# Two attention blocks in one launch: a unit's maxima transposed behind the query projection, in the maxima's own PSUM bank

## The chip, the cores and the metric

The kernel runs on one core of a Trainium2 chip. The metric is the device time of one execution in microseconds (us). A core has TensorE (PE in the profile; its weight loads are listed apart as PEld), VectorE (DVE), ScalarE (ACT), GpSimd (POOL) and SyncE (SP), which issues the transfers. TensorE writes its results into the eight banks of PSUM; VectorE and ScalarE read them there.

## What is computed

Eight images of 512 channels and 1024 tokens, in float32, go through two blocks. Cut to what matters:

```python
def block(x, layer):                        # x: [8 images, 512 channels, 1024 tokens]
    xn = group_norm(x, 32 groups) * gamma + beta
    q, k, v = wq @ xn + bq, wk @ xn + bk, wv @ xn + bv      # 8 heads of 64 channels
    for each head:
        scores = scale * q.T @ k                            # [1024, 1024]
        ctx = softmax(scores, axis=keys) @ v
    y = wo @ ctx + bo
    if layer == 0:
        y = layer_norm(y, over the channels) * ln_gamma + ln_beta
    return y + x

out = block(block(x, 0), 1)
```

## The kernel before, in words

**Images and units.** The blocks are run one after the other, each over its 8 images, so the program goes through 16 images in turn (`i`). The attention of an image is cut into 8 units (`u`): a pair of heads and one half (512) of the queries. Heads 0 and 1 of a pair lie on partitions 0 to 63 and 64 to 127. A unit is gone through in four steps (`s`), each with two tiles of 128 keys (`jt`).

**Precision.** Queries and keys are held as two parts each (`q_high` and `q_low`, `k_high` and `k_low`) in a rounded float32 format that PE multiplies in one pass. ScalarE writes the high part from PSUM (`split_q`, L652), VectorE the low part from the same bank (`split_q`, L817). A product of queries and keys is the sum of three matmuls (`products`, L478). A projection (`project`, L393) is 4 x 3 = 12 matmuls of a 128x128 weight by 512 columns; that of the values (`v_tile`, L435) has the same form. The value products (`value_step`, L507) are plain float32 and show two records for each matmul.

**The maxima.** The softmax needs a maximum for each query, and it is taken a unit ahead. `max_step` (L448) multiplies the high parts alone into `max_ps`, two banks, one for each head; VectorE reduces them (`row_max`, L835). There are eight such steps in a unit, two in each step `s`. After the eighth, `both_halves` (L841) writes the negated maxima of the two heads into columns 0 and 64 of `neg_max`. `max_rows` then transposes the four tiles of `neg_max` on PE (L460), so that the maxima stand as rows, and ScalarE copies them into `m_rows` (`take_max`, L658). In the next unit `less_max` (L485) adds these rows to the scores by a matmul with ones, and ScalarE takes the exponential (`exp_step`, L668) out of PSUM into a ring of four buffers `e`.

**Banks.** Of PSUM's eight banks four hold scores, two the maxima (`max_ps`), one the value products (`acc_ps`) and one (`work_ps`) serves whatever comes in turn: the projections of keys and queries, the transposed maxima, the column sums, the statistics of the next image's group norm. Every use of `work_ps` goes through `fill_work`, which waits until the user before has been read.

**The order.** Each engine has its own queue, written out by hand; semaphores tie them together. A `Count` is a semaphore with a fixed number of increments in an image, and `at(i, k)` is its value after `k` of them. On PE a step is: a maxima matmul pair, the scores of two key tiles, a second maxima pair, then in some steps a projection into `work_ps`, and then the value products of the two key tiles before. In the last step (`Q_STEP`, 3) of units 0 to 5 the projection is that of the queries two units on (`q_tile`), and behind the value products `max_rows` ends the step. In unit 6 no queries are left to project; `max_rows` stands there too, for unit 7. The maxima of an image's first unit are made in the tail of the image before, between the output projection's tiles, and use `acc_ps`. ScalarE's queue has in the last step the two exponentials, `split_q` and `take_max` in that order.

**Running sums.** GpSimd adds the exponentials (`sum_step`, L1027 and L1030), which gives the softmax's denominators; they are inverted by VectorE (`invert`, L848), and GpSimd scales the context (L1036).

Of the kernel before, what the change touches and what calls it, by code (L numbers as in the profile page):

```python
# [8 lines left out]
ACT = mybir.ActivationFunctionType  # L9
# [4 lines left out]
HEADS, D = 8, 64  # L14
# [5 lines left out]
UNITS = 2 * PAIRS  # L20
KT = T // P
STEPS = KT // 2
# [13 lines left out]
Q_STEP = 3  # L36
# [47 lines left out]
def attention_blocks(nc, x, out, middle, weights, wv_in, wo_in, columns, rows, constants):  # L84
    with ExitStack() as ctx_:
# [17 lines left out]
        identity, group_mean, ones = consts[:, 0:P], consts[:, P:2 * P], consts[:, 2 * P:2 * P + D]  # L103
# [11 lines left out]
        m_rows = sb("m_rows", [P, 2, HALF], F32R)  # L115
# [100 lines left out]
        def columns_of(tile, n=P):  # L216
            return slice(tile * n, (tile + 1) * n)
# [34 lines left out]

        GROUP_SIZE = (2, CT, PIECES - 2 - CT)

        @block.sync
        def _(sp):
            for n in range(2):
# [112 lines left out]
        def _(pe):  # L370
            work_user = []

            def fill_work(*users):

                for counter, value in work_user:
                    pe.wait_ge(counter.sem, value)
                work_user[:] = users
# [35 lines left out]
            def q_tile(i, layer, u):  # L413
                pe.wait_ge(w_low, PIECES * layer + piece(0, u // 2) + 1)
                if u < 2:
                    pe.wait_ge(exp_done.sem, exp_done.at(i, 0))
                    dst = scores_ps[:, 1 + u, :]
                else:
                    fill_work((q_low_done, q_low_done.at(i, u + 1)))
                    dst = work_ps[:, :]  # L420
                for kt in range(CT):
                    mm = project(dst, 0, u // 2, u % 2, kt)
                mm.then_inc(q_acc.sem, 1)
# [15 lines left out]
            def max_step(i, u, m):  # L439

                half, it = m // QUERY_TILES, m % QUERY_TILES
                if m == 0:
                    pe.wait_ge(q_high_done.sem, q_high_done.at(i, u + 1))
                if it == 0:
                    pe.wait_ge(k_high_done.sem, k_high_done.at(i, 2 * (u // 2) + half + 1))
                pe.wait_ge(max_done.sem, max_done.at(i, MAXES * u + m))
                for head in range(2):
                    mm = pe.matmul(max_ps[:, head, :], q_high[OWN[head], u % 2, columns_of(it)],  # L448
                                   k_high[OWN[head], u // 2 % 2, columns_of(half, HALF)], start=True, stop=True)
                mm.then_inc(max_acc.sem, 1)  # L450

            def max_rows(i, u):
                pe.wait_ge(max_both.sem, max_both.at(i, u + 1))
                if u:
                    fill_work((m_done, m_done.at(i, u + 1)))
                else:
                    pe.wait_ge(ctx_raw.sem, ctx_raw.at(i, 0))
                rows = work_ps if u else acc_ps
                for it in range(QUERY_TILES):
                    mm = pe.transpose(rows[0:D + 1, columns_of(it)], neg_max[:, it, :], identity)  # L460
                mm.then_inc(mt_acc.sem, 1)

            def products(i, layer, u, jt):
# [80 lines left out]
            def body(i, layer, following):  # L544

                more = following is not None
                work_user[:] = [(ln_done, ln_done.at(i if layer == 0 else B, 0)), (l_taken, l_taken.at(i, 0)),
                                (k_low_done, k_low_done.at(i, 1))]
                for u in range(UNITS):
                    last = u == UNITS - 1  # L550
                    for s in range(STEPS):
                        if not last:
                            max_step(i, u + 1, 2 * s)
                        score_step(i, layer, u, s)
                        if not last:
                            max_step(i, u + 1, 2 * s + 1)
                        half = key_half(u, s)
                        if half is not None:
                            k_tile(i, layer, u // 2 + 1, half)
                        if s == Q_STEP and u + 2 < UNITS:  # L560
                            q_tile(i, layer, u + 2)
                        if more and (u, s) == MEANS_AT:
                            group_means(i + 1)
                        if more and (u, s) == VARS_AT:
                            group_vars(i + 1)
                        if s:
                            value_step(i, u, 2 * s - 2)
                            value_step(i, u, 2 * s - 1)
                        elif u:
                            value_step(i, u - 1, KT - 2)  # L570
                            value_step(i, u - 1, KT - 1)
                        if s == SUM_STEP and u:
                            sum_step(i, u - 1)
                        if s == STEPS - 1 and not last:
                            max_rows(i, u + 1)
                if more:
                    k_tile(i + 1, following, 0, 0, first=True)
                value_step(i, UNITS - 1, KT - 2)
                value_step(i, UNITS - 1, KT - 1)
                if more:  # L580
                    k_tile(i + 1, following, 0, 1)
                    q_tile(i + 1, following, 0)
                sum_step(i, UNITS - 1)
                if more:
                    q_tile(i + 1, following, 1)
                for n in range(OUT_TILES):
                    out_tile(i, layer, n, more)
                    if more:
                        max_step(i + 1, 0, n)
                        if n in V_BEHIND:  # L590
                            v_tile(i + 1, following, V_BEHIND[n])
                    if layer == 0 and n >= 1:
                        token_turn(i, n - 1)
                if more:
                    max_rows(i + 1, 0)
                    v_tile(i + 1, following, KT - 1)
                if layer == 0:
                    token_turn(i, OUT_TILES - 1)
# [21 lines left out]
        def _(act):  # L620
# [34 lines left out]
            def take_max(i, u):  # L655
                act.wait_ge(mt_acc.sem, mt_acc.at(i, u + 1))
                act.wait_ge(s_acc.sem, s_acc.at(i, max(KT * (u - 1), 0)))
                nc.scalar.activation(m_rows[0:D + 1, u % 2, :], (work_ps if u else acc_ps)[0:D + 1, :], ACT.Copy).then_inc(m_done.sem, 1)  # L658

            def exp_step(i, u, jt):  # L660
                act.wait_ge(s_acc.sem, s_acc.at(i, KT * u + jt + 1))
# [28 lines left out]
            def body(i, layer, following, swap):  # L690
                more = following is not None
                for u in range(UNITS):
                    for s in range(STEPS):
                        exp_step(i, u, 2 * s)
                        exp_step(i, u, 2 * s + 1)
                        half = key_half(u, s)
                        if half is not None:
                            split_k(i, layer, u // 2 + 1, half)
                        if s == 0 and u:
                            take_context(i, u - 1)  # L700
                        if s == SUM_STEP and u:
                            take_sum(i, u - 1)
                        if s == Q_STEP and u + 2 < UNITS:
                            split_q(i, layer, u + 2)
                        if s == STEPS - 1 and u + 1 < UNITS:
                            take_max(i, u + 1)
                        if swap and (u, s) in SWAP_AT:
                            split_w(1, SWAP_AT.index((u, s)), w_raw[:, :])
                        if more and (u, s) in X_HIGH_AT:
                            ct = X_HIGH_AT.index((u, s))  # L710
                            normalise(i + 1, ct)
                            split_x(i + 1, ct, x_in[:, ct % 2, :])
                if more:
                    split_k(i + 1, following, 0, 0)
                take_context(i, UNITS - 1)
                if more:
                    split_k(i + 1, following, 0, 1)
                    split_q(i + 1, following, 0)
                take_sum(i, UNITS - 1)
                if more:  # L720
                    split_q(i + 1, following, 1)
                if layer == 0:
                    for n in range(OUT_TILES - 1):
                        ln_affine(i, n)
                if more:
                    take_max(i + 1, 0)
                if layer == 0:
                    ln_affine(i, OUT_TILES - 1)
# [395 lines left out]
```

## Time and profile before

| | |
|---|---|
| three runs | 4200.37, 4201.69, 4202.09 us; median 4201.69 us |
| the profiled execution | 4200.79 us, of which 4199.0 us are the profile's span |
| granted TensorE clock, mean | 0.994 of full speed |
| PE busy | 98% of the span |
| DVE, POOL, ACT busy | 59%, 57%, 39% |

A row of the timeline or of the groups is: start (timeline only), length, engine, line of the kernel, operation, output <- inputs, shape, and the count of instructions that it stands for; what stands in brackets is how long the engine was idle before, and what released it. For PE a shape such as `128*64` is the tile of the array that the weights fill. Matmuls overlap, and their ends are modelled, so it is the starts that tell how fast PE gets on.

### The profile page before, as it was taken

To read this page: it belongs to the slowest core of one execution; us is meant where nothing else is said; L and a number is where in the kernel's file an instruction comes from. 1 tells how busy PE (TensorE), PEld (TensorE's weight loads), DVE (VectorE), ACT (ScalarE), POOL (GpSimd) and SP (SyncE) were. 2 spreads that over 40 slices of the span, in tenths; PEclk is the share of its full clock that TensorE was granted. 3 is DMA by queue.
4 is the path that set the end of the run, shared out by engine and by line. 5 is a ranking of instruction groups with operands and counts; after the bars stand their busy time and mean duration, and the time that the engine had idled before them with its cause. 6 is when DMAs were issued, how large, how long until landed. Compare 5 with 4: busy or idle time off the path is not lost.

```text
span 4199.0 us, 60536 instructions
## 1 busy us (share of the span) xinstructions
PE 4109.8 (98%) x21312; PEld 2340.8 (56%) x21312; DVE 2471.8 (59%) x3102; ACT 1639.3 (39%) x2069; POOL 2409.9 (57%) x1162
## 2 busy tenths in 40 slices
PE   8999999999999999999999999999999999999999
PEld 5555555555555555555455555555555555555554
DVE  5665666656666566666666556465564646546554
ACT  3434524345243452434434335143451424424243
POOL 2746827468274582745636558374673736737375
PEclk9999999999999999999999999999999999999999
DMA  2011010110101101011110110101001010010101
GB/s 82 21 33 40 21 51 21 31 42 21 51 21 31 42 21 51 21 31 56 38 58 23 36 36 21 51 21 43 29 21 52 20 56 26 16 51 16 51 1 36
DMA packets 108766, 145.48 MB, mean 35 GB/s; under 512 B 6848, under 2 KB 72512, under 8 KB 108224
## 3 DMA queue, kind: packets, MB, share of 16 engines
q1 hardware_dynamic: 108480, 141.51, 10.7%
q8 instruction: 199, 3.26, 0.3%
q14 instruction: 87, 0.71, 0.1%
HBM read 107.93 MB, written 33.55 MB: 34 GB/s over the span
## 4 chain that ended last, share of the span: by engine, by line
PE 91%; DVE 3%; ACT 2%; issue 2%; POOL 1%; DMA 1%; ACTq 0%; SPq 0%; DVEq 0%; POOLq 0%
PE acc_ps L507 21%; PE scores_ps L478 15%; PE work_ps L393 14%; PE scores_ps L534 11%; PE scores_ps L435 8%; PE max_ps L448 8%; PE scores_ps L485 5%; PE scores_ps L393 3%; PE work_ps L515 3%; PE work_ps L460 2%; DVE xn L802 1%; DVE half_max L835 1%; ACT x_in L638 1%; ACT e L668 1%; PE work_ps L541 1%
## 5 line engine op out<-in xcount | busy, mean ns | idle before, releaser
L1030 POOL TENSOR_TENSOR e_sum<-e_sum,e 128x1024 f32<-128x1024 f32 x768 | 1869.9, 2435 | 338.3 <-ACT e L668 297.0
L835 DVE TENSOR_REDUCE half_max<-max_ps 128x2 f32<-128x1024 f32 x1024 | 1252.6, 1223 | 875.0 <-PE max_ps L448 858.5
L668 ACT ACTIVATE e<-scores_ps 128x1024 f32<-128x1024 f32 x1024 | 997.1, 1022 | 735.7 <-PE scores_ps L485 719.4
L507 PE MATMUL acc_ps<-e,v 128*64 128x512 f32 x4096 | 993.5, 606 | 0.0
L1027 POOL TENSOR_TENSOR e_sum<-e 128x1024 f32<-128x1024 f32 x128 | 306.9, 2397 | 947.1 <-ACT e L668 947.1
L393 PE MATMUL work_ps<-xn,wqk 128*128 128x512 f32 x2496 | 639.2, 404 | 10.0 <-DVE xn L802 9.9
L393 PEld LDWEIGHTS work_ps<-xn,wqk 128*128 128x128 f32 x2496 | 455.1, 189 | 188.0 <-issue 88.6
L448 PE MATMUL max_ps<-k_high,q_high 64*128 64x512 f32 x2048 | 472.0, 456 | 55.0 <-issue 32.6
L507 PEld LDWEIGHTS acc_ps<-e,v 128*64 128x64 f32 x4096 | 248.8, 136 | 466.0 <-issue 442.2
L848 DVE RECIPROCAL inv_sum<-inv_sum 128x128 f32<-128x128 f32 x512 | 450.8, 919 | 59.3 <-ACT inv_sum L680 59.3
L448 PEld LDWEIGHTS max_ps<-k_high,q_high 64*128 64x128 f32 x2048 | 193.1, 184 | 469.1 <-issue 299.2
L478 PE MATMUL scores_ps<-q_high,k_high 64*128 64x512 f32 x2048 | 415.9, 402 | 2.5 <-DVE y_out L886 2.0
L478 PE MATMUL scores_ps<-q_low,k_high 64*128 64x512 f32 x2048 | 410.2, 395 | 0.0
L478 PE MATMUL scores_ps<-q_high,k_low 64*128 64x512 f32 x2048 | 408.2, 394 | 0.0
L435 PE MATMUL scores_ps<-wv,xn 128*128 128x512 f32 x1536 | 388.9, 402 | 0.0
L485 PE MATMUL scores_ps<-m_rows,one_rows 64*128 64x512 f32 x2048 | 386.8, 393 | 0.0
L435 PEld LDWEIGHTS scores_ps<-wv,xn 128*128 128x128 f32 x1536 | 278.4, 188 | 83.7 <-issue 27.6
L686 ACT ACTIVATE y_out<-work_ps,cols 128x128 f32<-128x128 f32 x256 | 96.2, 455 | 376.1 <-PE work_ps L541 376.1
L1042 POOL TENSOR_TENSOR ln_rstd<-ln_var,minus_half 128x1 f32<-128x1 f32 x64 | 35.2, 549 | 359.9 <-DVE ln_var L872 359.9
L1036 POOL TENSOR_TENSOR heads_out<-heads_out,inv_sum 128x512 f32<-128x512 f32 x128 | 180.7, 1411 | 99.7 <-DVE inv_sum L848 99.7
L478 PEld LDWEIGHTS scores_ps<-q_high,k_high 64*128 64x128 f32 x2048 | 195.5, 186 | 72.0 <-ACT e L668 38.1
L534 PE MATMUL scores_ps<-heads_out,wo 128*128 128x512 f32 x512 | 230.7, 595 | 0.0
(88 smaller groups left out, 3087.2 us busy)
## 6 DMA issues: line engine op xcount, KB each, us to landing
x_in<-middle SPq DMA_DIRECT2D x64, 512.0 KB, 3.4
x_in<-in_x SPq DMA_DIRECT2D x56, 512.0 KB, 3.6
x_res<-in_x SPq DMA_DIRECT2D x64, 256.0 KB, 3.0
middle<-y_out SPq DMA_DIRECT2D x64, 256.0 KB, 2.4
x_res<-middle SPq DMA_DIRECT2D x64, 256.0 KB, 3.2
out<-y_out SPq DMA_DIRECT2D x64, 256.0 KB, 2.0
heads_out<-in_x SPq DMA_DIRECT2D x4, 512.0 KB, 7.0
wo<-in_wo SPq DMA_DIRECT2D x2, 1024.0 KB, 8.2
```

The costliest lines, as they stand in the source:

```text
L393: mm = pe.matmul(dst, wqk[:, pair, which, w_part, columns_of(kt)], xn[:, x_part, kt, columns_of(half, HALF)], start=kt == 0 and n == 0, st ...
L435: mm = pe.matmul(scores_ps[:, 2 * (jt % 2), :], xn[:, x_part, kt, columns_of(jt)], wv[:, w_part, kt, :], start=kt == 0 and n == 0, stop=kt ...
L448: mm = pe.matmul(max_ps[:, head, :], q_high[OWN[head], u % 2, columns_of(it)], k_high[OWN[head], u // 2 % 2, columns_of(half, HALF)], star ...
L478: pe.matmul(scores_ps[:, 2 * (jt % 2) + head, :], k_part[OWN[head], pair, keys], q_part[OWN[head], ring, :], start=n == 0, stop=False)
L485: mm = pe.matmul(scores_ps[:, 2 * (jt % 2) + head, :], one_rows[OWN[head], :], m_rows[OWN[head], u % 2, :], start=False, stop=True)
L507: mm = pe.matmul(acc_ps[OWN[head], :], v[:, jt, at:at + D], e[:, jt % RING, head, :], start=jt == 0, stop=jt == KT - 1)
L534: mm = pe.matmul(scores_ps[:, 1 + 2 * (n % 2), :], lhs, rhs, start=kt == 0, stop=kt == CT - 1)
L668: nc.scalar.activation(e[:, jt % RING, :, :], scores_ps[:, 2 * (jt % 2):2 * (jt % 2) + 2, :], ACT.Exp)\
L835: nc.vector.tensor_reduce(half_max[:, half, it, :], max_ps[:, :, :], AX_X, ALU.max, negate=True)\
L848: nc.vector.reciprocal(place, place).then_inc(inv_done.sem, 1)
L1027: nc.gpsimd.tensor_tensor(total, e[:, 0, :, :], new, ALU.add).then_inc(sum_done.sem, 1)
L1030: nc.gpsimd.tensor_tensor(total, total, new, ALU.add).then_inc(sum_done.sem, 1)
```

## The change

`max_rows` of units 1 to 6 is called right behind `q_tile`, in front of the step's value products, and not behind them. For every unit but an image's first, the transposes go into the first bank of `max_ps` and not into `work_ps`, so they no longer go through `fill_work`. The first maxima matmul pair of a unit from the third on (`m == 0 and u > 1`) waits until ScalarE has copied the transposed maxima of the unit before out of that bank. For the last unit, `max_rows` keeps its place behind the value products. ScalarE's `take_max` reads the other bank; the order of its queue stays as it was, though it is written differently.

```diff
+        def rows_ps(u):
+
+            return max_ps[:, 0, :] if u else acc_ps[:, :]
...
             def max_step(i, u, m):
...
                 if m == 0:
                     pe.wait_ge(q_high_done.sem, q_high_done.at(i, u + 1))
+                if m == 0 and u > 1:
+
+                    pe.wait_ge(m_done.sem, m_done.at(i, u))
...
             def max_rows(i, u):
                 pe.wait_ge(max_both.sem, max_both.at(i, u + 1))
-                if u:
-                    fill_work((m_done, m_done.at(i, u + 1)))
-                else:
+                if u == 0:
                     pe.wait_ge(ctx_raw.sem, ctx_raw.at(i, 0))
-                rows = work_ps if u else acc_ps
                 for it in range(QUERY_TILES):
-                    mm = pe.transpose(rows[0:D + 1, columns_of(it)], neg_max[:, it, :], identity)
+                    mm = pe.transpose(rows_ps(u)[0:D + 1, columns_of(it)], neg_max[:, it, :], identity)
                 mm.then_inc(mt_acc.sem, 1)
...
                         if s == Q_STEP and u + 2 < UNITS:
                             q_tile(i, layer, u + 2)
+                            max_rows(i, u + 1)
...
-                        if s == STEPS - 1 and not last:
+                        if s == STEPS - 1 and u == UNITS - 2:
                             max_rows(i, u + 1)
...
             def take_max(i, u):
...
-                nc.scalar.activation(m_rows[0:D + 1, u % 2, :], (work_ps if u else acc_ps)[0:D + 1, :], ACT.Copy).then_inc(m_done.sem, 1)
+                nc.scalar.activation(m_rows[0:D + 1, u % 2, :], rows_ps(u)[0:D + 1, :], ACT.Copy).then_inc(m_done.sem, 1)
...
-                        if s == Q_STEP and u + 2 < UNITS:
-                            split_q(i, layer, u + 2)
                         if s == STEPS - 1 and u + 1 < UNITS:
+                            if u + 2 < UNITS:
+                                split_q(i, layer, u + 2)
                             take_max(i, u + 1)
```

## Rows read from the trace of the kernel before

**Rows 1.** The page: PE's busy time, and the chain that ended last.
```profile
PE 4109.8 (98%) x21312; PEld 2340.8 (56%) x21312; DVE 2471.8 (59%) x3102; ACT 1639.3 (39%) x2069; POOL 2409.9 (57%) x1162
...
PE 91%; DVE 3%; ACT 2%; issue 2%; POOL 1%; DMA 1%; ACTq 0%; SPq 0%; DVEq 0%; POOLq 0%
PE acc_ps L507 21%; PE scores_ps L478 15%; PE work_ps L393 14%; PE scores_ps L534 11%; PE scores_ps L435 8%; PE max_ps L448 8%; PE scores_ps L485 5%; PE scores_ps L393 3%; PE work_ps L515 3%; PE work_ps L460 2%; DVE xn L802 1%; DVE half_max
```

**Rows 2.** Timeline of PE at the end of one unit's fourth step.
```profile
973.26 3.02 PE L393 MATMUL work_ps<-xn,wqk 128*128 128x512 f32 x12
976.21 1.94 PE L507 MATMUL acc_ps<-e,v 128*64 128x512 f32 x8
978.08 0.65 PE L460 MATMUL work_ps<-consts,neg_max 128*65 128x128 f32 x4
978.66 0.50 PE L448 MATMUL max_ps<-k_high,q_high 64*128 64x512 f32 x2
```

**Rows 3.** Timeline of PE: the first and the last of 96 such places.
```profile
84.26 3.02 PE L393 MATMUL work_ps<-xn,wqk 128*128 128x512 f32 x12
...
89.08 0.65 PE L460 MATMUL work_ps<-consts,neg_max 128*65 128x128 f32 x4
...
4118.18 3.03 PE L393 MATMUL work_ps<-xn,wqk 128*128 128x512 f32 x12
...
4123.00 0.65 PE L460 MATMUL work_ps<-consts,neg_max 128*65 128x128 f32 x4
```

**Rows 4.** Timeline of PE's weight loads at the place of rows 2.
```profile
976.21 0.20 PEld L507 LDWEIGHTS acc_ps<-e,v 128*64 128x64 f32 x4 [0.35 <-issue]
...
978.07 0.41 PEld L460 LDWEIGHTS work_ps<-consts,neg_max 128*65 128x65 f32 x4 [0.81 <-issue]
```

**Rows 5.** Timeline of VectorE at the place of rows 2.
```profile
974.63 0.17 DVE L841 TENSOR_REDUCE neg_max<-half_max 128x8 f32<-128x16 f32 x1
...
977.03 0.75 DVE L817 SCALAR_TENSOR_TENSOR q_low<-work_ps,bqs,q_high 128x512 fp32r<-128x512 f32 x1 [0.56 <-ACT q_high L652]
```

**Rows 6.** Waits of the weight loads: us in total, times, longest us.
```profile
PEld work_ps L460 <- issue: 77.9, 96, 0.8
```

**Rows 7.** Timeline of PE: value products followed by maxima.
```profile
981.50 1.94 PE L507 MATMUL acc_ps<-e,v 128*64 128x512 f32 x8
983.37 0.50 PE L448 MATMUL max_ps<-k_high,q_high 64*128 64x512 f32 x2
```

**Rows 8.** Timeline of PE ahead of an image of layer 1.
```profile
2939.86 3.02 PE L435 MATMUL scores_ps<-wv,xn 128*128 128x512 f32 x12
2942.72 0.60 PE L460 MATMUL acc_ps<-consts,neg_max 128*65 128x128 f32 x4
2943.07 0.71 PE L435 MATMUL scores_ps<-wv,xn 128*128 128x512 f32 x2
```

**Rows 9.** Timeline of PE ahead of the first image.
```profile
60.43 3.03 PE L435 MATMUL scores_ps<-wv,xn 128*128 128x512 f32 x12
63.30 0.60 PE L460 MATMUL acc_ps<-consts,neg_max 128*65 128x128 f32 x4
63.83 0.50 PE L448 MATMUL max_ps<-k_high,q_high 64*128 64x512 f32 x2
```

**Rows 10.** Timeline of PE's weight loads at the place of rows 9.
```profile
63.07 0.59 PEld L460 LDWEIGHTS acc_ps<-consts,neg_max 128*65 128x65 f32 x4
```

**Rows 11.** Timeline of ScalarE at the place of rows 2.
```profile
972.27 1.97 ACT L668 ACTIVATE e<-scores_ps 128x1024 f32<-128x1024 f32 x2 [2.63 <-PE scores_ps L485]
976.32 0.69 ACT L652 ACTIVATE q_high<-work_ps,bqs 128x512 fp32r<-128x512 f32 x1 [2.07 <-PE work_ps L393]
978.76 0.59 ACT L658 ACTIVATE m_rows<-work_ps 65x512 fp32r<-65x512 f32 x1 [1.76 <-PE work_ps L460]
980.90 1.02 ACT L668 ACTIVATE e<-scores_ps 128x1024 f32<-128x1024 f32 x1 [1.55 <-PE scores_ps L485]
```

**Rows 12.** Timeline of GpSimd at the start of the seventh unit's sums.
```profile
1005.59 2.40 POOL L1027 TENSOR_TENSOR e_sum<-e 128x1024 f32<-128x1024 f32 x1 [2.59 <-ACT e L668]
```

## The prediction

> **What bounds the kernel now.** I read the page first for the engine that sets the end, then the waits of TensorE's weight loads, then the timeline around one unit's end on TensorE, ScalarE and VectorE, then the same place in the other images. TensorE (PE) is busy 98% of the span and 91% of the chain that ended last is PE work, the value products (L507) first [rows 1]. So a microsecond counts only if it leaves PE's own queue, and what the other engines do counts only where PE waits for them.
>
> The place is the end of a unit's fourth step. Its order today is: the projection of the queries for the unit after next (L393, 12 matmuls), two value steps (L507, 8 records), four transposes of the maxima (L460), and then the first maxima matmul of the next unit (L448). In the image that I read they start at 973.26, 976.21, 978.08 and 978.66 [rows 2]. So the projection takes 2.95 us up to the values, the values 1.87 us up to the transposes, the transposes 0.58 us up to the maxima: 5.40 us from one end to the other. The reader should see that this is one pattern and not one case: 8 units less the last two give 6 such places in an image, 96 in 16 images, and I looked at the starts of all 96; the first and the last of them have the same distance of 4.82 us from projection to transposes [rows 3]. The 448 transposes into work_ps are 112 groups of four; the other 16 belong to the seventh unit, which projects no queries and whose transposes the change leaves where they are.
>
> Is there a wait in front of the transposes that the change could remove? They wait for work_ps, which the projection filled and which VectorE's split (L817) releases last. That split ends at 977.03 + 0.75 = 977.78, and the transposes' first weight load starts at 978.07 [rows 4, 5]: released 0.29 us early. The waits agree: the weight loads of L460 stood idle 96 times for "issue" and never for the split, at most 0.8 us each [rows 6]. That 0.8 us is the weight loader idling while the value products still stream: where the values are followed directly by the maxima, with no transposes, the next start is also 1.87 us after the values' start [rows 7]. So **no semaphore stall is removed**. What is left to gain is only the price of a different neighbour on PE.
>
> **The change part by part.**
>
> *The wait for work_ps at the transposes* (96 times) goes, and with it the hold of the maxima on that bank. It was met 0.29 us early: worth nothing. The next user of work_ps comes behind the next unit's first scores, whose exponential starts at 980.90 [rows 11], more than 3 us after the split: nothing there either.
>
> *The four transposes leave their place between values and maxima.* The distance from transposes to maxima was 0.58 us [rows 2], and from values to the next matmul it is 1.87 us with transposes behind them [rows 2] and 1.87 us with maxima behind them [rows 7]. So taking them out saves 0.58 us.
>
> *They are put between the projection and the values.* This costs two terms. (a) Projection to transposes: no row has L393 in front of L460, but the value projection L435 is the same form (12 matmuls of 128*128, 512 columns), and it stands in front of L460 before layer 1's images and before the first image. There the distance is 2.86 and 2.87 us [rows 8, 9] against 2.95 us in front of the values: 0.09 us less. The reason is in the weight loads: the transposes' first load starts at 63.07, 0.23 us before their first matmul, while the projection still streams [rows 9, 10]; in front of the values the load starts with the matmul, at 976.21, after 0.35 us idle [rows 4]. (b) Transposes to values: no row has L460 in front of L507. From L460 to the 64-row maxima it takes 0.53 us when the load was early [rows 9], and to a 128*128 matmul 0.35 us [rows 8]. The values are 128*64, so a change of tile shape stands behind the transposes, as with the maxima. I take 0.53; the bounds are 0.35 and the old 0.58.
>
> *Sum.* Afterwards: 2.86 + 0.53 + 1.87 = 5.26 us against 5.40, so 0.14 us saved at each place, 96 x 0.14 = 13.4 us (with 2.87 it is 12.5; I go on with 13). Bounds: with 0.35 in (b) it is 5.08 us, 0.32 saved, 31 us; if the new neighbours cost what the old ones did (2.95 + 0.58 + 1.87) nothing is saved.
>
> The Trainium skill ("TensorE: Matmul & The Clock Gate", Part 2, "What happens when you issue a matmul") says that PE pulls weight loads ahead of matmuls in flight. Taken for every load, that would have hidden the transposes' loads behind the value products too, and the move would be worth nothing. By the rows it holds behind a 128*128 projection [rows 10] and not behind the values, where load and matmul start together [rows 2, 4]; hence 13 us by the rows and 0 by the rule.
>
> *The new wait.* The transposes now fill max_ps, so the next unit's first maxima matmul (m = 0) must wait until ScalarE has copied them (L658). Behind that wait on PE stands everything of the next unit. When is the copy done? The projection's start is the same, 973.26; the transposes start at 973.26 + 2.86 = 976.12. Today the copy starts 978.76 - 978.08 = 0.68 us after the transposes [rows 2, 11], so at 976.80 at the earliest. In front of it ScalarE has the query split (L652), 976.32 to 977.01 [rows 11], so the copy runs from about 977.02 to 977.61. The maxima matmul now wants to start at 973.26 + 5.26 = 978.52. A release 0.29 us early cost nothing today, so the copy has until 978.23: it is ready 0.6 us before that. ScalarE stood idle 2.07 us before the query split here [rows 11], and between 2.07 and 2.16 us at all 96. Cost: nothing; cover: the value products, 1.87 us. Without the cover it would be up to about 1.5 us at each place.
>
> *The wait of the transposes for the maxima's reduction* (L841) now comes earlier. The reduction ends at 974.63 + 0.17 = 974.80 [rows 5], the transposes want 976.12: 1.32 us of slack, the projection being the cover. Nothing.
>
> *What is late next.* The two value steps end 0.44 us later relative to the projection. The next exponential reuses their buffers, but it starts only behind the next unit's scores, at 980.90 today [rows 11], more than 2 us later. The subtraction of the maxima (L485) gets m_rows earlier, where it did not wait before. No DMA is issued by anything that moves, and the queues of SP and GpSimd are not passed. GpSimd starts the seventh unit's sums after 2.59 us of idleness, waiting for the exponential [rows 12]; so what the first six units save is not given back to it.
>
> **The rivals.**
>
> *A, the sum above:* 0.09 us (with 0.58 in (b)) to 0.22 us (half-way to the 0.32) saved at each place, 8.6 to 21 us.
>
> *B, the change does not do what it does here:* the transposes cost the same in front of the values as behind them, because the values' first load has to wait for the transposes as the transposes had to for the values. Speaks for it: no row shows L460 followed by L507. Against it: the row before the first image, where a change of shape behind early loads costs 0.53 and not 0.58 [rows 9], and the 0.09 of term (a). Time: 0 to 8 us saved.
>
> *C, more is hidden:* the values' loads behind the transposes as cheap as those of a 128*128 projection (0.35): 31 us saved, 4171. Against it: the values' loads were nowhere early.
>
> *D, slower: the new wait.* One mechanism: ScalarE's copy is late for the maxima. It decides once the copy ends after about 978.23, 0.6 us later than worked out. If one exponential (about 1 us, half of the 1.97 us for two [rows 11]) stood in front of the query split, the copy would end near 978.63, the maxima would start at 978.92 instead of 978.52, 0.40 lost and 0.14 gained: 96 x 0.26 = 25 us slower, 4227. For it: PE is the bound, so nothing hides it, and a bank shared by two uses ties PE to ScalarE. Against it: the 2.07 us of idleness at all 96 places. The Trainium skill ("PSUM — Partial Sum Buffer", summary of rules) advises to read PSUM while matmuls run from a different bank than the one they write; the next maxima go to the bank being read, so this rule speaks for D. By the rows, the value products into another bank cover the copy, so it is worth nothing here.
>
> **How the numbers follow.** Chances: A 0.72, B 0.14, C 0.06, D 0.08. The profiled execution took 4200.79 us, 1.79 more than its span, and the median of the three runs is 4201.69, 0.90 above it. 4200.79 - 13 = 4187.8, and against the median 4188.7; I predict 4188.5. Case A alone reaches from 4180 to 4193. For 8 in 10, I take all of A and the better half of B: 4179 to 4197, leaving out C, D and the rest of B, about 0.2. About 0.2% (8.4 us) is what a measurement of this kernel can tell from no change. Faster by more than that: A but for its lowest edge, and C: 0.77. Within it: B and that edge: 0.15. Slower: D: 0.08.
>
> **What the changed profile would show.** Right: L460 stands between L393 and L507, its first weight load before its first matmul, L393 to L460 2.86 us; L460 to L507 0.53; from the projection's start to the maxima 5.26 us, at all 96 places; the copy L658 directly behind L652, more than 0.8 us before the maxima; no wait of L448 for L658. B shows as 0.58 or more from L460 to L507, C as 0.35, D as weight loads of L448 waiting for m_rows. The prediction is wrong if the values' start moves by more than 0.58 us or if time turns up elsewhere, such as in the image's tail, where ScalarE and VectorE stand on the chain.

## The result, and the profile after

The changed kernel takes 4184.55 us (median of 6 runs, 4181.05 to 4187.48) against 4200.57 us of the kernel before (6 runs, 4197.15 to 4202.09, the three above among them). The ratio is 0.9964, with a 95% interval from 0.9952 to 0.9976: 16 us faster, between 10 and 20. The profiled execution took 4187.48 us, its span is 4185.7 us, 13.3 us shorter than before.

The page's line of busy times, against the first of [rows 1]:

```profile
PE 4094.3 (98%) x21312; PEld 2350.0 (56%) x21312; DVE 2474.1 (59%) x3102; ACT 1629.4 (39%) x2069; POOL 2411.1 (58%) x1162
```

PE has the same 21312 matmuls and is busy 15.5 us less; it is still the bound. The lines of the kernel have moved: the projection is L397, the maxima matmuls L455, the transposes L464, the value products L511, ScalarE's copy L663. The timeline of PE in the changed kernel, at the place that answers to [rows 2]:

```profile
970.09 3.03 PE L397 MATMUL work_ps<-xn,wqk 128*128 128x512 f32 x12
972.96 0.60 PE L464 MATMUL max_ps<-consts,neg_max 128*65 128x128 f32 x4
973.49 1.94 PE L511 MATMUL acc_ps<-e,v 128*64 128x512 f32 x8
975.36 0.50 PE L455 MATMUL max_ps<-k_high,q_high 64*128 64x512 f32 x2
```

The starts are 2.87, 0.53 and 1.87 us apart, 5.27 us from the projection to the maxima, where [rows 2] give 2.95, 1.87 and 0.58, 5.40 us. It is one pattern again: from the projection to the maxima all 96 places take 5.26 to 5.30 us, and took 5.40 or 5.41 before.

The weight loads at this place, to be held against [rows 4]:

```profile
972.73 0.59 PEld L464 LDWEIGHTS max_ps<-consts,neg_max 128*65 128x65 f32 x4
973.49 0.20 PEld L511 LDWEIGHTS acc_ps<-e,v 128*64 128x64 f32 x4 [0.17 <-issue]
...
975.35 0.19 PEld L455 LDWEIGHTS max_ps<-k_high,q_high 64*128 64x128 f32 x2 [0.81 <-issue]
```

The transposes' first load now starts 0.23 us before their first matmul and has no idle time in front of it; before, it started with the matmul. The loads of the values and of the maxima start with their matmuls, as before. ScalarE at the same place, the answer to [rows 11]:

```profile
973.16 0.69 ACT L657 ACTIVATE q_high<-work_ps,bqs 128x512 fp32r<-128x512 f32 x1 [2.08 <-PE work_ps L397]
973.74 0.58 ACT L663 ACTIVATE m_rows<-max_ps 65x512 fp32r<-65x512 f32 x1
977.59 1.02 ACT L673 ACTIVATE e<-scores_ps 128x1024 f32<-128x1024 f32 x1 [3.26 <-PE scores_ps L489]
```

The copy follows the query split at once and ends at 974.32, 1.03 us before the maxima.

**Where the time went.** Added up over the 96 places, projection to maxima takes 518.47 us before and 505.43 us after: 13.0 us, 0.136 us at each.

A second gain lies outside the places, in the image that loads the second block's weights. In the fourth step of its units 0 to 3, ScalarE's queue has a piece of the new weights (L626) right behind the copy of the maxima. VectorE's part of that piece (L758) waits for ScalarE's, and the row maxima behind it in VectorE's queue then come late for PE. The first of these four steps, before and then after:

```profile
1925.59 0.59 ACT L658 ACTIVATE m_rows<-work_ps 65x512 fp32r<-65x512 f32 x1 [1.76 <-PE work_ps L460]
1926.73 0.69 DVE L758 SCALAR_TENSOR_TENSOR wqk<-w_raw,wqk 128x512 fp32r<-128x512 f32 x1 [2.12 <-ACT wqk L626]
1928.62 0.50 PE L448 MATMUL max_ps<-k_high,q_high 64*128 64x512 f32 x2 [0.77 <-DVE half_max L835]
```

```profile
1921.42 0.58 ACT L663 ACTIVATE m_rows<-max_ps 65x512 fp32r<-65x512 f32 x1
1922.55 0.71 DVE L763 SCALAR_TENSOR_TENSOR wqk<-w_raw,wqk 128x512 fp32r<-128x512 f32 x1 [0.25 <-ACT wqk L631]
1925.21 0.40 PE L455 MATMUL max_ps<-k_high,q_high 64*128 64x512 f32 x2
```

An earlier copy makes an earlier piece, and PE's wait of 0.77 us is gone. Of the eleven profiles of this study, the three whose transposes stand behind the values and in work_ps have this wait four times; the other eight don't have it. From the first maxima matmul behind each of these four places to the next value product it is 1.05 us less after the change; behind the third, a later wait for VectorE grows from 1.62 to 2.43 us and takes 0.8 us back. That is 3.4 us net, and 16.4 with the places.

The rest differs too, but no run shows that the change does it. The stretch of this image from the first of its six places to the last, without the places themselves, went from 113.9 to 105.9 us, and 4.6 of these 8.0 us go with TensorE's granted clock: before, its mean was 0.94 and 0.85 in the last two of the five gaps between places, with 10.2 us at the lower level of 1.2 GHz; after, it was 1.00. The other nine profiles have 3.4 to 6.8 us at 1.2 GHz in this image, at either place of the transposes. The 15 tails between images (last place of one to first place of the next) add up to 1979 us before and 1987 us after; in the five other profiles whose tails hold the same instructions they lie between, at 1982 in the one with a single idle copy, which is as fast as the change. Outside that image and the tails, nothing between the places moved by more than 0.1 us in an image.

### The profile page after: what moved, and what is told of

The parts are those of the page before. It is cut to its first block, busy times and chain, and to the rows that moved or that the text cites. A ratio compares the mean times of both kernels' runs of the same rounds, so it can differ in the third digit from the quotient of the medians.

```text
span 4185.7 us, 60436 instructions
## 1 busy us (share of the span) xinstructions
PE 4094.3 (98%) x21312; PEld 2350.0 (56%) x21312; DVE 2474.1 (59%) x3102; ACT 1629.4 (39%) x2069; POOL 2411.1 (58%) x1162
## 4 chain that ended last, share of the span: by engine, by line
PE 91%; DVE 3%; ACT 2%; issue 2%; DMA 1%; POOL 1%; SPq 0%; ACTq 0%; DVEq 0%; POOLq 0%
PE acc_ps L511 21%; PE scores_ps L482 15%; PE work_ps L397 14%; PE scores_ps L538 11%; PE scores_ps L439 8%; PE max_ps L455 8%; PE scores_ps L489 5%; PE scores_ps L397 3%; PE work_ps L519 3%; PE max_ps L464 1%; DVE xn L807 1%; DVE half_max L840 1%; ACT x_in L643 1%; ACT e L673 1%; PE work_ps L545 1%
## 5 line engine op out<-in xcount | busy, mean ns | idle before, releaser
L511 PE MATMUL acc_ps<-e,v 128*64 128x512 f32 x4096 | 991.6, 605 | 0.0
L397 PE MATMUL work_ps<-xn,wqk 128*128 128x512 f32 x2496 | 644.4, 406 | 10.3 <-DVE xn L807 10.3
L397 PEld LDWEIGHTS work_ps<-xn,wqk 128*128 128x128 f32 x2496 | 457.9, 191 | 190.2 <-issue 89.0
L455 PE MATMUL max_ps<-k_high,q_high 64*128 64x512 f32 x2048 | 470.8, 455 | 57.8 <-issue 32.8
L511 PEld LDWEIGHTS acc_ps<-e,v 128*64 128x64 f32 x4096 | 248.3, 136 | 447.8 <-issue 424.1
L455 PEld LDWEIGHTS max_ps<-k_high,q_high 64*128 64x128 f32 x2048 | 193.4, 184 | 530.9 <-issue 359.7
```

The source lines that it names most:

```text
L397: mm = pe.matmul(dst, wqk[:, pair, which, w_part, columns_of(kt)], xn[:, x_part, kt, columns_of(half, HALF)], start=kt == 0 and n == 0, st ...
L511: mm = pe.matmul(acc_ps[OWN[head], :], v[:, jt, at:at + D], e[:, jt % RING, head, :], start=jt == 0, stop=jt == KT - 1)
```

## The experiments

The theory, S: PE pays where neighbours in its queue have different tile shapes. Across a change of shape the next weight load isn't early and the stream breaks; the change removes one such break (128*64 to 128*65, which needs more than 64 columns and so behaves as the 128*128 shape). Rivals: P, it is the neighbour that counts (a projection hides loads, value products don't, whatever the shapes); W, what pays is waits at semaphores (the transposes no longer wait for the query split, and the copy is earlier); B, the bank pays by itself.

**The bank alone.** The changed kernel with the transposes back behind the values:

```diff
                             q_tile(i, layer, u + 2)
-                            max_rows(i, u + 1)
...
-                        if s == STEPS - 1 and u == UNITS - 2:
+                        if s == STEPS - 1 and not last:
                             max_rows(i, u + 1)
```

> The bank alone: the transposes stay behind the value products, but go into the maxima's bank, and the next maxima matmul waits for ScalarE's copy. Theory (only the place pays, and the value products are the cover of the new wait): the copy ends 1.28 us after the transposes' start, as before, so the maxima start about 1.3 to 1.4 us after the transposes and not 0.58: 0.75 to 0.85 us lost at each of 96 places, 72 to 82 us slower than before, about 4277. Rival (the bank pays, since the transposes no longer share work_ps with the query split): as fast as the change, 4185 to 4190.

Measured: 4286.77 us, ratio 1.0209 (1.0189 to 1.0228), 87 us slower. Its timeline of PE, then of ScalarE:

```profile
725.69 3.02 PE L397 MATMUL work_ps<-xn,wqk 128*128 128x512 f32 x12
728.64 1.94 PE L511 MATMUL acc_ps<-e,v 128*64 128x512 f32 x8
730.50 0.65 PE L464 MATMUL max_ps<-consts,neg_max 128*65 128x128 f32 x4
731.98 0.50 PE L455 MATMUL max_ps<-k_high,q_high 64*128 64x512 f32 x2 [0.82 <-issue]
```

```profile
731.19 0.59 ACT L662 ACTIVATE m_rows<-max_ps 65x512 fp32r<-65x512 f32 x1 [1.76 <-PE max_ps L464]
```

From transposes to maxima it is 1.48 us in place of 0.58: the copy ends at 731.78, and PE goes on 0.20 us later. The stretch is 6.285 us, 0.884 more than before, and 96 x 0.884 = 85 us. The bank alone does harm, as the theory says; the loss was 5 us larger than its upper end, because I had left most of those 0.20 us out.

**The place alone.** The kernel before with the transposes moved in front of the values, still in work_ps:

```diff
                             q_tile(i, layer, u + 2)
+                            max_rows(i, u + 1)
...
-                        if s == STEPS - 1 and not last:
+                        if s == STEPS - 1 and u == UNITS - 2:
                             max_rows(i, u + 1)
```

> The place alone: the transposes go in front of the value products but stay in work_ps, and so wait there for VectorE's split of the queries. Theory: the split ended 4.52 us after the projection's start, so the transposes start at about 4.6 and not 2.87 us; the whole stretch is 4.6 + 0.53 + 1.87 = 7.0 us against 5.40 before: 1.6 us lost at each of 96 places, 154 us slower than before, about 4354. Rival (the place pays and the bank is nothing but tidiness): as fast as the change.

Measured: 4361.99 us, ratio 1.0388 (1.0368 to 1.0407), 162 us slower. Its timeline of PE, then of VectorE:

```profile
762.18 3.02 PE L393 MATMUL work_ps<-xn,wqk 128*128 128x512 f32 x12
766.85 0.62 PE L460 MATMUL work_ps<-consts,neg_max 128*65 128x128 f32 x4 [1.66 <-DVE q_low L818]
767.41 1.94 PE L507 MATMUL acc_ps<-e,v 128*64 128x512 f32 x8
769.27 0.50 PE L448 MATMUL max_ps<-k_high,q_high 64*128 64x512 f32 x2
```

```profile
765.96 0.75 DVE L818 SCALAR_TENSOR_TENSOR q_low<-work_ps,bqs,q_high 128x512 fp32r<-128x512 f32 x1 [0.56 <-ACT q_high L653]
```

PE stands 1.66 us until the split has left work_ps. The stretch is 7.10 us, 1.70 more than before, 163 us in all. So neither half of the change pays alone: the new bank is what makes the new place free, and the new place is what gives the new bank's wait its cover: work of PE, here the values, that runs while ScalarE copies.

**Between the value steps.** The changed kernel with the transposes between the two value steps:

```diff
                             q_tile(i, layer, u + 2)
-                            max_rows(i, u + 1)
...
                             value_step(i, u, 2 * s - 2)
+                            if s == Q_STEP and u + 2 < UNITS:
+                                max_rows(i, u + 1)
                             value_step(i, u, 2 * s - 1)
```

> The changed kernel, with the transposes between the two value steps: the tile shape changes twice more than with the change, and the copy still has the second value step as cover. Theory S (each change of shape has its price): 2.95 + 1.01 + 0.58 + 1.01 = 5.55 us for the stretch, where 1.01 is 0.48 + 0.53 for the two pairs of a value step by the starts inside the value products of before; 0.15 us more than before, 0.28 more than the change: about 14 us slower than before, 4215. The copy would end about 0.3 us before the maxima, just in time. Rival (what pays is that the copy is earlier and the wait for the query split is gone): as fast as the change, 4185 to 4190.

Measured: 4213.76 us, ratio 1.0036 (1.0021 to 1.0050), 14 us slower than before.

```profile
949.50 3.02 PE L397 MATMUL work_ps<-xn,wqk 128*128 128x512 f32 x12
952.45 1.08 PE L511 MATMUL acc_ps<-e,v 128*64 128x512 f32 x4
953.46 0.65 PE L464 MATMUL max_ps<-consts,neg_max 128*65 128x128 f32 x4
954.04 1.08 PE L511 MATMUL acc_ps<-e,v 128*64 128x512 f32 x4
955.05 0.50 PE L455 MATMUL max_ps<-k_high,q_high 64*128 64x512 f32 x2
```

2.95 + 1.01 + 0.58 + 1.01 = 5.55 us, as S has it. By the count of changes of shape, 2 give 5.27 us (the change), 3 give 5.40 (before) and 4 give 5.55, about 0.14 us apiece. Here too the transposes don't wait for the query split and the copy is earlier than before, so W falls at the places: the same semaphores, and 14 us lost in place of 16 gained. It holds only in the weight-loading image, whose four waits are gone here too.

**Shape or neighbour: a square of four.** Place (behind or in front of the values) by shape (65 or 64 columns of weights). The Trainium skill ("TensorEngine Tiling (Array Packing)", "Restrictions and Gotchas") lists column tiling and the transposition of float32 as excluding each other, which no run here shows; so all four use plain float32 matmuls by the identity, which give the same rows. With 64 columns the second head's maxima are left out. The edits, on the kernel before and on the changed kernel alike:

```diff
-                    mm = pe.transpose(rows[0:D + 1, columns_of(it)], neg_max[:, it, :], identity)
+                    mm = pe.matmul(rows[0:D + 1, columns_of(it)], neg_max[:, it, 0:D + 1], identity, start=True, stop=True)
```

with `D` for `D + 1`, there and in ScalarE's copy, in the narrow ones.

Old place, wide:

> The kernel before, with the four transposes replaced by plain float32 matmuls by the identity (same result, 65 columns of weights, two records each). It is the base of a square of four: old or new place, 65 or 64 columns of weights. Estimate from the rows of before: a plain record of 128 columns and its load take about 0.11 us, so the four take about 1.0 us where the transposes took 0.58, 0.4 us more at 128 places (112 with the transposes of units 1 to 7, 16 with those of unit 0): about 50 us slower than before, 4250, under every theory. Only the differences inside the square tell the theories apart.

Old place, narrow:

> As the one before it, but with 64 columns of weights in place of 65, so that the tile has the shape 128*64 of the value products that stand in front of it. The second head's maxima are left out (its row stays zero). Theory S (the price is the change of tile shape between neighbours, and the weight load is early only where the shape stays): values to these matmuls loses its price, so it is 0.1 to 0.15 us faster at each of 112 places than the wide one at the old place, 11 to 17 us, and about as fast as the wide one at the new place. Rival P (what counts is the neighbour: the projection's matmuls hide a load, the value products do not): the same time as the wide one at the old place within 4 us.

New place, wide:

> The changed kernel with plain matmuls of 65 columns of weights, 128*128 tiles as the projection in front of them. Theories S and P alike: as the change itself, 0.13 us at each of 96 places faster than the wide one at the old place, about 13 us; the first weight load about 0.2 us before the first matmul.

New place, narrow:

> The changed kernel with plain matmuls of 64 columns of weights: at the new place the change of tile shape now stands between projection and these matmuls, and none between them and the values. The second head's maxima are left out. Theory S: the number of changes of shape is that of the wide one at the new place, so the same time within 5 us, and about the same as the narrow one at the old place; the first weight load is not early behind the projection (2.95 us from projection to it and not 2.87), and from the last of them to the values it is less. Rival P: the load is early behind the projection here too (2.87 us), and it is 10 us or more faster than the narrow one at the old place.

Measured, with the mean of the stretch from projection to maxima over the 96 places:

| | time, us | ratio to before | stretch, us |
|---|---|---|---|
| old place, 65 columns | 4249.06 | 1.0125 (1.0109 to 1.0140) | 5.838 |
| old place, 64 columns | 4239.05 | 1.0092 (1.0077 to 1.0108) | 5.686 |
| new place, 65 columns | 4233.20 | 1.0088 (1.0074 to 1.0102) | 5.701 |
| new place, 64 columns | 4236.76 | 1.0092 (1.0076 to 1.0107) | 5.686 |

One kernel stands out: the wide one at the old place, with three changes of shape between projection and maxima where the other three have two. One column less at the old place gives what the move gives: 0.15 us against 0.14. The medians tell less than the stretches: one column less at the old place is worth 10 us in them, somewhat under the 11 to 17 expected, and the move of the wide ones 16. The move also saves the 3.4 us of waits in the weight-loading image, which the column doesn't. PE's timeline in the wide and in the narrow one at the old place:

```profile
904.07 3.03 PE L393 MATMUL work_ps<-xn,wqk 128*128 128x512 f32 x12
907.03 1.94 PE L507 MATMUL acc_ps<-e,v 128*64 128x512 f32 x8
908.90 1.09 PE L460 MATMUL work_ps<-consts,neg_max 128*65 128x128 f32 x8
909.91 0.50 PE L448 MATMUL max_ps<-k_high,q_high 64*128 64x512 f32 x2
```

```profile
903.18 3.03 PE L393 MATMUL work_ps<-xn,wqk 128*128 128x512 f32 x12
906.14 1.94 PE L507 MATMUL acc_ps<-e,v 128*64 128x512 f32 x8
907.91 1.04 PE L460 MATMUL work_ps<-consts,neg_max 128*64 128x128 f32 x8
908.88 0.50 PE L448 MATMUL max_ps<-k_high,q_high 64*128 64x512 f32 x2
```

Behind the same values, the wide ones start 1.87 us after them and the narrow ones 1.77; from there to the maxima it is 1.01 and 0.97. The weight loads of the narrow ones, at the old and at the new place:

```profile
907.84 0.87 PEld L460 LDWEIGHTS work_ps<-consts,neg_max 128*64 128x64 f32 x8 [0.64 <-issue]
```

```profile
669.96 0.85 PEld L464 LDWEIGHTS max_ps<-consts,neg_max 128*64 128x64 f32 x8 [0.35 <-issue]
```

and of the wide ones, at the old and at the new place:

```profile
908.89 0.85 PEld L460 LDWEIGHTS work_ps<-consts,neg_max 128*65 128x65 f32 x8 [0.81 <-issue]
```

```profile
954.05 1.02 PEld L464 LDWEIGHTS max_ps<-consts,neg_max 128*65 128x65 f32 x8
```

At the old place, behind value products, the narrow load is early (907.84 against 907.91); at the new place, behind the projection, it is not (its first matmul starts at 669.97). The wide ones are the reverse: not early at the old place (908.89 against 908.90), and 0.23 us early at the new one (the first matmul starts at 954.28). So P falls, and S stands. What is shown is the sum of both effects of a change of shape, the late load and the broken stream; they weren't taken apart.

The Trainium skill ("TensorEngine Tiling (Array Packing)", "Tiling Modes", "Key Properties") says: "Changing tiling mode (not just tile) drains the TensorE." This trace agrees, with 0.14 to 0.15 us for each change of shape that is saved or added here.

**The new wait, pushed.** The changed kernel with one or four idle copies on ScalarE behind the projection's end and in front of the query split:

```diff
...
                             if u + 2 < UNITS:
+                                act.wait_ge(q_acc.sem, q_acc.at(i, u + 3))
+                                for k in range(4 * u, 4 * (u + 1)):
+                                    act.wait_ge(idle_done.sem, idle_done.at(i, k))
+                                    nc.scalar.activation(idle[:, :], consts[:, :], ACT.Copy).then_inc(idle_done.sem, 1)
                                 split_q(i, layer, u + 2)
...
```

With one copy, each `4` is a `1`. Left out are the buffer that the idle copies write, their semaphore and a wait for the constants that they read.

One:

> The changed kernel, with one idle copy of 320 columns on ScalarE (about 0.42 us, an estimate from 0.60 us for 512 columns and 1.06 for 1024) between the projection's end and the query split, at all 96 places, so the copy of the maxima is that much later. In the changed kernel the copy ends 1.03 us before the next maxima matmul. Theory (value products cover the new wait with 0.7 us or more to spare): no change against the changed kernel, 0.9964 of before within 0.1%. Rival (the copy is just in time, or a copy that runs beside the value products costs PE something): 10 us or more slower than the changed kernel.

Four:

> The same with four idle copies one behind the other, 1.7 to 1.9 us in all with the semaphores between them. Theory: the copy now ends 0.65 to 0.9 us after the time at which the maxima would start, so PE waits there 0.7 to 1.0 us at each of 96 places: 67 to 96 us slower than the changed kernel, about 4250 to 4280, and the weight loads of the maxima wait for m_rows. Rival (the next unit's first step has slack elsewhere that takes this up): less than 30 us.

Measured: with one, 4184.93 us, ratio 0.9960 (0.9946 to 0.9974), no different from the change. With four, 4292.14 us, ratio 1.0217 (1.0200 to 1.0234), 107 us slower than with one. ScalarE with one, and then with four:

```profile
734.08 0.47 ACT L715 ACTIVATE idle<-consts 128x320 f32<-128x320 f32 x1 [2.16 <-PE work_ps L399]
734.46 0.67 ACT L659 ACTIVATE q_high<-work_ps,bqs 128x512 fp32r<-128x512 f32 x1
735.03 0.58 ACT L665 ACTIVATE m_rows<-max_ps 65x512 fp32r<-65x512 f32 x1
```

```profile
728.35 1.97 ACT L715 ACTIVATE idle<-consts 128x320 f32<-128x320 f32 x4 [2.16 <-PE work_ps L399]
730.23 0.67 ACT L659 ACTIVATE q_high<-work_ps,bqs 128x512 fp32r<-128x512 f32 x1
730.80 0.58 ACT L665 ACTIVATE m_rows<-max_ps 65x512 fp32r<-65x512 f32 x1
```

and PE with one and with four:

```profile
734.33 1.94 PE L513 MATMUL acc_ps<-e,v 128*64 128x512 f32 x8
736.20 0.50 PE L457 MATMUL max_ps<-k_high,q_high 64*128 64x512 f32 x2
```

```profile
728.60 1.94 PE L513 MATMUL acc_ps<-e,v 128*64 128x512 f32 x8
731.57 0.50 PE L457 MATMUL max_ps<-k_high,q_high 64*128 64x512 f32 x2 [1.04 <-ACT q_high L659]
```

With one, the copy ends at 735.61, 0.59 us before the maxima, and the values keep their 1.87 us. With four it ends at 731.38, the maxima start 0.19 us later, and the values are followed after 2.97 us: 1.10 us lost at this place and 104 us over all 96. The bracket names the instruction before the copy; the time shows that the copy is meant. The loss lies above the 67 to 96 us expected, since the idle copies took 1.97 us and the release 0.19. So the wait is real, and it is free in the change only because the values take longer than the copy.

## Why the prediction was right

- **No stall is removed.** Right at the 96 places: W would have made the version between the value steps as fast as the change; it was 14 us slower than before. Missed in one image: four waits of PE for VectorE went, 3.4 us net, since the copy is earlier. The prediction looked for a wait in front of the transposes, and not for one that hangs on what stands behind the copy in ScalarE's queue.
- **Term (a), projection to transposes, 2.86.** 2.87, with the load 0.23 us early.
- **Term (b), transposes to values, 0.53.** 0.53. No row had these two neighbours; the row that fitted was the one with a change of shape behind an early load, not the one that ended in a projection.
- **The sum.** 5.26 forecast, 5.27 measured; 13 us forecast, 13.0 in the 96 places. The medians lie 16 us apart (10 to 20), and the places with the four waits give 16.4. That the spans of the two profiles differ by 13.3, so close to the forecast, is luck: 8 us less in the weight-loading image and 8 us more in the tails cancel there.
- **The new wait costs nothing.** Right: the copy ended 1.03 us before the maxima, where 0.9 was worked out, since it starts 0.1 us before the split's row ends. That a release 0.29 us early costs nothing fits the 0.10 to 0.24 us that a release by ScalarE takes when PE stands waiting. "Up to about 1.5 us" without the cover was too much: at the old place the loss was 0.88 us, and at the new place it would be 974.32 + 0.20 - 973.49 = 1.03 us (an estimate from the starts above).
- **Rival B** is out by 0.53, **C** by the values' first load, which starts with its matmul, **D** by the copy's time. D's point of decision is only bracketed: half a microsecond of delay costs nothing, two cost 1.1 us.
- **The rule of early loads.** Taken for every load it gave 0 us; the square shows where it ends, at a change of tile shape.
- **Not foreseen:** beside the four waits, that the rest of the profile wanders by some microseconds (4.6 with the clock in the weight-loading image, 8 in the tails), as much as half of what was to be measured.

## What to carry to other kernels

On a full PE queue, look at the tile shapes of neighbours: order matmuls so that equal shapes stand together, and price a move by rows with the same pair of neighbours before and behind. A bank that is free at the new place can be worth a new wait, if a row shows work of more than the copy's length between the two; move the work and its bank together, since each alone cost five and ten times here what both gained. For gains of a few tenths of a per cent, add up the starts at the places themselves, since the rest of a profile wanders as much. Then look through that rest for waits that are gone or new: here one that stood behind the moved copy on another engine was worth a fifth of the gain.

## What the runs showed that was not expected

- The column count decides: 65 columns of weights behave as the 128-column shape, 64 as that of the value products, and that one column was worth 0.15 us at each place (5.838 against 5.686).
- A release by ScalarE reaches a waiting PE in 0.18 us on average (0.10 to 0.24 over the 96 places of the bank alone and the 96 with four idle copies), one by VectorE in 0.15 (the 96 of the place alone).
- Where the shape stays, neighbours overlap: in the narrow version at the new place a value product starts before the last of the narrow matmuls, as PE's timeline there shows:

```profile
669.97 0.98 PE L464 MATMUL max_ps<-consts,neg_max 128*64 128x128 f32 x7
670.68 0.64 PE L511 MATMUL acc_ps<-e,v 128*64 128x512 f32 x1
670.78 0.27 PE L464 MATMUL max_ps<-consts,neg_max 128*64 128x128 f32 x1
670.89 1.88 PE L511 MATMUL acc_ps<-e,v 128*64 128x512 f32 x7
```
